# Low half of the context tiles on Pool, in a perceiver layer on 8 cores

**Profile.** How to read it: one execution, slowest core, us unless ns; L and a number is a source line. 1 busy time by engine, 2 the same in 40 slices (tenths; PEclk the granted TensorE clock), 3 DMA queues, 4 the chain that set the end, 5 groups by cost and what they waited for, 6 DMA issues and landing times. The chain is left out here.

```text
span 916.1 us, 15439 instructions; the slowest of 8 cores (909.6 to 916.1 us)
## 1 busy us (share of the span) xinstructions
PE 860.1 (94%) x5070; PEld 678.1 (74%) x5070; DVE 673.8 (74%) x1600; ACT 514.2 (56%) x1064; POOL 383.5 (42%) x475
## 2 busy tenths in 40 slices
PE   7979999998999999998999999989999999999897
PEld 6757687776777777776776777767767778768785
DVE  4765689998775899998667999986669777753333
ACT  3454368777442788875426777854258556631412
POOL 1456125665762365666631665666422001010012
PEclk9999999999999999999999999999999999999999
DMA  8625122224120222233211222242012221130730
GB/s 231 206 78 187 35 70 70 75 96 127 50 64 11 72 97 70 76 79 119 56 36 64 68 94 75 70 139 58 24 46 72 86 69 47 36 127 1 206 118 7
DMA packets 42208, 75.88 MB, mean 83 GB/s; under 512 B 4560, under 2 KB 16848, under 8 KB 41104
## 3 DMA queue, kind: packets, MB, share of 16 engines
q1 hardware_dynamic: 42128, 74.89, 26.4%
HBM read 64.26 MB, written 10.62 MB: 82 GB/s over the span
## 5 line engine op out<-in xcount | busy, mean ns | idle before, releaser
L796 ACT CAST x_pT_hi<-x_ps_pT 128x512 fp32r<-128x512 f32 x256 | 149.4, 584 | 135.1 <-PE x_ps_oT L629 123.9
L604 PE MATMUL x_ps_s<-x_kT_hi,x_q 128*128 128x512 f32 x512 | 209.2, 414 | 13.1 <-DVE x_max_new L961 10.4
L976 DVE TENSOR_TENSOR x_pT_lo<-x_ps_pT,x_pT_hi 128x512 fp32r<-128x512 f32 x256 | 175.5, 687 | 47.2 <-ACT x_pT_hi L796 45.3
L617 PE MATMUL x_ps_pT<-all_ident,all_p 128*128 128x128 f32 x1024 | 153.9, 273 | 4.9 <-DVE x_pT_lo L976 4.9
L617 PEld LDWEIGHTS x_ps_pT<-all_ident,all_p 128*128 128x128 f32 x1024 | 126.0, 141 | 39.2 <-DVE x_pT_lo L976 9.0
L781 ACT ACTIVATE all_p<-all_p,x_max_new 128x1024 f32<-128x1024 f32 x128 | 147.5, 1153 | 5.9 <-DVE x_max_new L961 5.7
L604 PEld LDWEIGHTS x_ps_s<-x_kT_hi,x_q 128*128 128x128 f32 x512 | 96.1, 188 | 49.0 <-DVE x_max_new L961 14.5
L629 PE MATMUL x_ps_oT<-x_pT_hi,x_v_hi 128*128 128x512 f32 x256 | 121.6, 475 | 1.0 <-ACT x_oT L802 1.0
L961 DVE CUSTOM_DVE_ANT_0 all_p<-x_ps_s,all_mask,x_max_mid 128x512 f32<-128x512 f32 x128 | 94.6, 744 | 14.4 <-PE x_ps_s L604 14.0
L961 DVE CUSTOM_DVE_ANT_0 all_p<-x_ps_s,all_mask,x_max_old 128x512 f32<-128x512 f32 x128 | 94.7, 744 | 9.7 <-DMA all_mask<-in_mask 5.2
L629 PE MATMUL x_ps_oT<-x_pT_lo,x_v_hi 128*128 128x512 f32 x256 | 101.1, 395 | 0.0
(11 more groups left out here) (223 smaller groups left out, 1741.9 us busy)
## 6 DMA issues: line engine op xcount, KB each, us to landing
x_q<-q_dram SPq DMA_DIRECT2D x30, 512.0 KB, 3.7
all_tw<-in_ffn_w SPq DMA_DIRECT2D x48, 256.0 KB, 2.6
x_c_in<-in_context SPq DMA_DIRECT2D x32, 256.0 KB, 3.2
ternary_dram<-x_trT SPq DMA_DIRECT2D x48, 128.0 KB, 1.8
all_p<-in_Wq SPq DMA_DIRECT2D x4, 1024.0 KB, 18.2
q_dram<-x_q SPq DMA_DIRECT2D x8, 512.0 KB, 3.0
all_mask<-in_mask SPq DMA_DIRECT2D x8, 512.0 KB, 7.0
x_c_in<-in_Wo SPq DMA_DIRECT2D x8, 512.0 KB, 3.6
```

The source lines that it names most:

```text
L604: last = nc.tensor.matmul(ps_s[n % 2][:, :], q[:, unit % 2, a, r * P:(r + 1) * P], b[:, u // QT, c * BANK:(c + 1) * BANK], start=(k == 0), ...
L617: last = nc.tensor.transpose(ps_pT[n % 2][:, r * P:(r + 1) * P], p[:, u % 2, r, e * P:(e + 1) * P], ident[:, :])
L796: nc.scalar.copy(pT_hi[:, n % 2, :], ps_pT[n % 2][:, :]).then_inc(pT_hi_done, 1)
L976: nc.vector.tensor_tensor(pT_lo[:, n % 2, :], ps_pT[n % 2][:, :], f32(pT_hi[:, n % 2, :]), ALU.subtract).then_inc(pT_lo_done, 1)
```

**Starting point.**

| | us |
|---|---|
| three runs | 917.92, 920.7, 921.66 |
| median | 920.7 |
| profiled execution, time | 917.88 |
| profiled execution, span of the slowest core | 916.1 |
| TensorE (PE) busy | 860.1 (94%) |
| VectorE (DVE) busy | 673.8 (74%) |
| ScalarE (ACT) busy | 514.2 (56%) |
| Pool (GpSimd) busy | 383.5 (42%) |

**Computes.**

```python
def layer(x, ctx, mask, ...):              # x (2, 256, 512), ctx (2, 4096, 512)
    x = x + cross_attention(layernorm(x), ctx, mask)
    x = x + differential_attention(layernorm(x))
    x = x + ternary_ffn(layernorm(x))

def cross_attention(h, ctx, mask):         # 16 heads of 128, 4 KV heads
    q = rmsnorm(heads(h @ Wq + bq)) * qn_w
    k = rmsnorm(heads(ctx @ Wk + bk)) * kn_w
    v = heads(ctx @ Wv + bv)
    p = softmax(q @ k.T / sqrt(128) + mask)
    return heads_joined(p @ v) @ Wo
```

**Change tried.** The subtraction that makes `cT_lo` leaves VectorE's program and stands in Pool's, at the item C of the same list, with a wait of its own for the buffer. The four loads of the query bias get a semaphore each in place of a common one.

```diff
-        bq_in = m.sem("bq_in")
+        bq_in = [m.sem(f"bq_in{g}") for g in range(NKV)]
...
-                sp.dma_start(bq_sb[:, cols], bq[cols].partition_broadcast(P)).then_inc(bq_in, 16)
+                sp.dma_start(bq_sb[:, cols], bq[cols].partition_broadcast(P)).then_inc(bq_in[g], 16)
...
-                        dve.wait_ge(bq_in, (i // QT + 1) * 16)
+                        dve.wait_ge(bq_in[g], 16)
...
-                elif what == "C":
-                    tile = part * ET + i
-                    dve.wait_ge(cT_hi_done, tile + 1)
-                    nc.vector.tensor_tensor(cT_lo[:, tile % 3].rearrange("p c n -> p (c n)"), c_in[:, tile % 2, :],
-                                            f32(cT_hi[:, tile % 3].rearrange("p c n -> p (c n)")), ALU.subtract)\
-                      .then_inc(cT_lo_done, 1)
...
+                elif what == "C":
+                    tile = part * ET + i
+                    pool.wait_ge(cT_hi_done, tile + 1)
+                    if tile >= 3:
+                        pool.wait_ge(v_ps, tile - 2)
+                    nc.gpsimd.tensor_tensor(cT_lo[:, tile % 3].rearrange("p c n -> p (c n)"), c_in[:, tile % 2, :],
+                                            f32(cT_hi[:, tile % 3].rearrange("p c n -> p (c n)")), ALU.subtract)\
+                      .then_inc(cT_lo_done, 1)
```

**Effect.** The edit cost 1.8% of the run time.

| | before | after |
|---|---|---|
| median of four runs each, us | 919.33 (917.92 to 921.66) | 935.86 (935.47 to 936.62) |
| ratio after / before | | 1.0178 (95%: 1.0151 to 1.0205) |
| profiled execution: time, us | 917.88 | 936.62 |
| span of its slowest core, us | 916.1 (core 0) | 934.8 (core 1) |
| granted TensorE clock, by core | 0.991 to 0.996 | 0.980 to 0.989 |

The account below looks back on a forecast made before the run. It took TensorE, busy 94% of the span, to bound the kernel where the change acts. Its terms summed as 920.7 + 15 - 3 + 1 = 933.7 us; it predicted 933 us, range 926 to 939.

Parts of the forecast that it names:

- Tile 3's projection moves by 5.0 us, three times, 15 us.: K projection of tile 3 on TensorE: waiting for cT_lo on Pool, it moves from 433.9 to 438.9, adding 3 x 5.0 us.
- Up to 3 us come back, since the waits for the sums of squares shrink.: K projections wait 9.6 us for ssq; subtractions for tiles 6 and 7 preceded it on VectorE, so up to 3 us goes.
- Context loads and Pool's share in the query stage cost 1 us.: Context loads and Pool's part of the query stage: about 1 us more in the sum.
- Other tiles have slack on Pool.: Subtractions for tiles other than tile 3, in Pool's order: they have slack, and the sum gives them no term.
- the prediction's 22 us: VectorE: 32 subtractions of 0.69 us, 22 us in all, leave it for Pool.
- The lighter VectorE makes up for it and the time stays at 920 us.: Strongest opposing case: VectorE, 22 us lighter, ends 9.6 us of ssq waits and some others; same time, chance 0.08.

**Why the prediction was right, with one term missing.**

The main cause of the 16.5 us is shown: on Pool, the low half of tile 3 of parts 1 to 3 stands behind a K scaling, two small additions and three ternary operations, and TensorE, whose next work is that tile's K projection, idles about 5 us, three times (15.2 us, against 1.3 us before), once in each of the three stretches in which a next part's tiles are projected. The projections behind these waits then run at half the clock for most or all of their length. With those three subtractions alone put back on VectorE, and 29 left on Pool, the kernel took 916.5 us against 920.4 us before; with all on Pool and tile 3 merely ahead of the ternary operations it took 918.6 us.

Point by point:

- *Tile 3's projection moves by 5.0 us, three times, 15 us.* The mechanism is right and the size 1 us too large. The three waits are 5.0, 5.2 and 5.0 us, but 0.45 us of each was there before, so the projection moved by 4.55, 4.77 and 4.55 us, 13.9 us in all. The term could be read from two timelines of the kernel before, because all that stands in Pool's queue ahead of the moved operation was already there, and because the operation's own time was taken from a Pool row of the same shape (1.28 us; measured 1.26 us there, 1.29 us as the median). The 0.45 us too much per stretch is one duration that the change itself shortened: Pool's first small addition fell from 0.65 to 0.20 us once the subtraction beside it on VectorE was gone, and took 0.65 us again with tile 3 back on VectorE. That the wait measured 5.0 us, the very figure of the predicted move, is a coincidence of these two.
- *Nothing was said of the clock.* This is the step that was missing: the sum counted only the wait. After 5 us of idleness the projection ran at a granted clock of 0.50 on the slowest core and took 5.26 instead of 2.89 us, 7.1 us in three stretches (6.6 us by the medians over the cores). With 84 matmuls that nobody reads put into each wait the clock stayed at 1.00, the three stretches were 7.0 us shorter, and the kernel took 928.6 us. The Trainium skill, "TensorE: Matmul & The Clock Gate" (section "What's actually happening"), says that the array's clock is gated by how busy TensorE has lately been, with 1.2 and 2.4 GHz as the two levels; the trace agrees, with 0.50 for the projection on the slowest core and 1.00 with the filler.
- *Up to 3 us come back, since the waits for the sums of squares shrink.* The size was about right, the place wrong. Those waits total 5.4 us before and 6.1 us after as medians over the cores (the 9.6 us of the slowest core before was not typical of the others). What came back lies outside the three stretches: 1.0 and 0.7 us between them and 0.5 us ahead of the first, 2.2 us. With the three critical subtractions on VectorE, the tail began 3.1 us earlier than before, as the median over the cores.
- *Context loads and Pool's share in the query stage cost 1 us.* This did not show: the first stretch starts 0.5 us earlier than before, not later.
- *Other tiles have slack on Pool.* Right: with tile 3 on VectorE the stretches took 9.3 us, as before, though the other tiles' subtractions took 1.29 us on Pool. On VectorE the median of the slowest core is 0.69 us, but single ones took up to 1.49 us, and the 32 add up to 28.7 us as the mean over the cores, not to the prediction's 22 us; no term of its sum hung on that. The Trainium skill, "GPSIMD Engine Reference" (section 3.1), gives Pool 1.96 times VectorE's time for a two-input float32 addition of 2048 elements; here, with 512 elements and a subtraction, the medians of the slowest cores (1.29 and 0.69 us) give 1.87 times, and tile 3 alone 1.4 times (1.26 against 0.91 us). That ratio alone would not have foretold the loss.
- *The lighter VectorE makes up for it and the time stays at 920 us.* It didn't: TensorE stood still for want of one tile, and a freer VectorE can't shorten that.

The terms as measured, 13.9 us of waiting and 6.6 us of clock less 2.2 us given back, make 18.3 us as medians over the cores. In the profiled executions the median core's span grew by 17.5 us (913.2 to 930.7) and the slowest's by 18.7 us (916.1 to 934.8); the medians of the runs grew by 16.5 us (13.9 to 18.8 by the interval of the ratio). Why the runs grew by some 2 us less than this sum is not shown. The prediction's own sum was 13 us, on a median before that came out 1.4 us lower with a fourth run. It left out 6.6 us and still came within 3 us of the measured time. That is partly luck: its wait was 1 us too large, its 1 us for the query stage did not show, its base was 1.4 us high, and the runs grew by less than the terms.

**What to carry to other kernels.**

When an operation moves to another engine, write down what stands ahead of it in that engine's queue, back to the last item that itself waits for the consumer's engine (here the K scaling, which waits for TensorE to transpose a tile). The moved result comes after that point by the sum of the operations in between, however idle the engine is on average. Then look for the one consumer that is next in line, since 29 of 32 operations here moved without loss and the other three cost 1.8%. Where the stall falls on TensorE, add the slow matmuls after it to the price of the wait, and try another place in the queue before giving the move up.

**What the runs showed of the hardware.**

A wait of TensorE can cost more than its length. After 5.0 to 5.2 us without a matmul the granted clock of the next projection was 0.50 to 0.65, and it took 4.21 to 5.26 us instead of 2.89; on the slowest core it was 0.50 for the whole of 5.26 us and 0.99 in the 5.35 us after that. After 1.55 us without a matmul, with the subtraction earlier in Pool's queue, the clock stayed at 1.00 on all eight cores, in two stretches. After 1.77 us in the remaining stretch it stayed at 1.00 on four cores and fell 0.5 to 1.0 us into the projection on the other four, which then took 4.42 us at 0.61. The wait was the same on all eight, so its length alone does not tell which core pays; what does is not shown here. With 84 matmuls of 128x128 bf16 run in the 5 us wait, 4.85 us of work that nobody reads, the clock stayed at 1.00 on every core.

An operation on Pool can take longer beside one on VectorE. Pool's addition of 128x4 numbers, 0.20 us in most places, took 0.65 us in the kernel before wherever VectorE subtracted tile 3's low half at the same time. With that subtraction on Pool it took 0.20 us there, and with tile 3 alone back on VectorE it took 0.65 us again, on every core.
